# A times t as two 64-row matmuls, each with its own partitions and PSUM bank

**Profile.** The page is one execution under the profiler, slowest core; times in us unless marked ns, Lnnn a source line. Parts: engine busy times, 40 slices in busy tenths (PEclk is TensorE's granted clock), DMA queues, the critical chain, the costliest instruction groups (busy, mean ns, idle before and its releaser), DMA issues. The chain is left out here.

```text
span 1370.0 us, 24203 instructions
## 1 busy us (share of the span) xinstructions
PE 1347.3 (98%) x8145; PEld 1177.5 (86%) x8145; DVE 1240.3 (91%) x1624; ACT 894.6 (65%) x1414; POOL 99.2 (7%) x122
## 2 busy tenths in 40 slices
PE   8999999999999999999999999999999999999997
PEld 7999988888888888888888888888888888888897
DVE  7898889899988999989999899998999989989985
ACT  5445567676676766776667766667666676576663
POOL 1100001100011000110011100110001100011000
PEclk9999999999999999999999999999999999999999
DMA  9987779998799987999889997899879998799943
GB/s 308 275 258 267 282 253 268 296 281 294 239 299 266 306 284 239 290 288 306 282 229 304 268 312 265 244 291 279 305 263 258 289 284 304 256 268 263 263 141 123
DMA packets 111802, 369.63 MB, mean 270 GB/s; under 512 B 12096, under 2 KB 24384, under 8 KB 111680
## 3 DMA queue, kind: packets, MB, share of 16 engines
q1 hardware_dynamic: 95840, 310.42, 63.9%
q0 software_dynamic: 15552, 56.63, 23.4%
q10 hardware_dynamic: 288, 1.05, 0.2%
HBM read 305.14 MB, written 62.91 MB: 269 GB/s over the span
## 5 line engine op out<-in xcount | busy, mean ns | idle before, releaser
L1213 PE MATMUL tb<-form,w_hi 128*128 128x512 f32 x3072 | 774.5, 394 | 5.9 <-DVE nu L886 4.3
L570 ACT ACTIVATE w_hi<-w_raw 128x1024 fp32r<-128x1024 f32 x448 | 475.0, 1060 | 424.0 <-PE tb L1213 344.7
L1213 PEld LDWEIGHTS tb<-form,w_hi 128*128 128x128 f32 x3072 | 555.9, 189 | 135.2 <-issue 19.3
L889 DVE TENSOR_TENSOR w_lo<-w_raw,w_hi 128x1024 fp32r<-128x1024 f32 x448 | 547.1, 1221 | 101.5 <-ACT w_hi L570 97.6
L1226 PEld LDWEIGHTS tb<-form,w_lo 128*128 128x128 f32 x3584 | 485.0, 190 | 30.8 <-DVE w_lo L889 0.6
L1226 PE MATMUL tb<-form,w_lo 128*128 128x256 f32 x3584 | 500.1, 282 | 0.2
L886 DVE TENSOR_TENSOR w_raw<-w_raw 128x1024 f32<-128x1024 f32 x204 | 248.3, 1217 | 0.0
L1221 PE MATMUL tb<-form,w_hi 128*128 128x256 f32 x1021 | 135.3, 286 | 4.0 <-DVE form L889 2.3
L1221 PEld LDWEIGHTS tb<-form,w_hi 128*128 128x128 f32 x1021 | 128.7, 194 | 7.7 <-ACT tb L570 3.0
L868 POOL DMA_DIRECT2D w_raw<-wT x52 | 47.0, 921 | 772.8 <-DVE w_lo L889 736.6
L889 DVE TENSOR_TENSOR form<-kept,form 128x1024 fp32r<-128x1024 f32 (+2 forms) x82 | 91.2, 1114 | 3.3 <-ACT form L570 3.2
(11 more groups left out here) (59 smaller groups left out, 535.3 us busy)
## 6 DMA issues: line engine op xcount, KB each, us to landing
w_raw<-wT SPq DMA_DIRECT2D x396, 512.0 KB, 5.6
kept<-xT SPq DMA_DIRECT2D x66, 512.0 KB, 6.3
outT<-y SPq DMA_DIRECT2D x56, 512.0 KB, 6.3
outT<-y POOLq DMA_DIRECT2D x56, 512.0 KB, 7.5
w_raw<-wT POOLq DMA_DIRECT2D x52, 512.0 KB, 8.1
x_first<-xT SPq DMA_DIRECT2D x46, 512.0 KB, 6.2
a_raw<-aT SPq DMA_DIRECT2D x56, 128.0 KB, 5.3
outT<-kept SPq DMA_DIRECT2D x16, 256.0 KB, 2.6
```

The lines of the kernel that those rows point to most:

```text
L570: return nc.scalar.activation(out, in_, COPY)
L889: return nc.vector.tensor_tensor(out, a, b, SUB)
L1213: last = nc.tensor.matmul(pair_bank(g), weights, form[f][:, k * TOKENS:(k + 1) * TOKENS], start=begins, stop=False, skip_group_check=True)
```

**Old kernel.**

| | before |
|---|---|
| median of three runs | 1370.86 us |
| the profiled execution's own time | 1371.61 us |
| span of the profiled execution | 1370.0 us |
| PE busy | 1347.3 us (98%), 8145 matmuls |
| PEld busy (weight loads, beside PE) | 1177.5 us (86%) |
| DVE (VectorE) busy | 1240.3 us (91%) |
| ACT (ScalarE) busy | 894.6 us (65%) |
| DMA busy share from 200 to 1280 us | 0.92 |
| granted TensorE clock, whole span | 0.997 of full speed |
| A times t by two matmuls (L1169) | 112 matmuls, 35.3 us busy |
| split of a: ScalarE, VectorE | 56 each, 408 and 423 ns (medians) |

**Reference program.**

```python
def _L0_cond_ref(x, weight, adapter_ids):
    w = weight[adapter_ids]
    return jnp.einsum('bsi,boi->bso', x, w)

def _L1_cond_ref(x, A, B, adapter_ids):      # RANK = 16, SCALING = 1
    Bx = jnp.einsum('bni,bri->bnr', x, B[adapter_ids])
    return jnp.einsum('bnr,bor->bno', Bx, A[adapter_ids]) * SCALING

x = x + _L0_cond_ref(x, L0_cond_weight, itok_B_3_7)
x = x + _L1_cond_ref(x, L1_cond_A, L1_cond_B, itok_B_3_7)
```

**Modification.**

`fold` now fills all 128 rows of t: the sum with a minus sign in the first 16 rows of every 32, with a plus sign in the other 16. a comes in a second layout, `aH`, half as wide: partitions 0 to 63 hold the first half of a's row, 64 to 127 the second half. Each of the two matmuls contracts over its own 64 partitions and writes its own bank of `ta`. VectorE's split of a is one `scalar_tensor_tensor` over 128x128 instead of a subtraction over 64x256: a times a 0/1 column (`lo_rows`) minus the high part. `fold` is made in the middle of the first batch instead of at the start, with eight additions instead of four. The code of the last batch's A times t is the same as before.

```diff
-        a_raw = [sb(f"a_raw{i}", 2 * P, f32) for i in range(2)]
-        a_parts = sb("a_parts", 2 * P, f32r)
+        a_raw = [sb(f"a_raw{i}", P, f32) for i in range(2)]
+        a_parts = sb("a_parts", P, f32r)
+        lo_rows = sb("lo_rows", 1, f32)
...
             def load_a(who, j):
-                sp.dma_start(a_raw[j % 2][:, :], aT[bass.ds(who, 1), j, :, :]
+                sp.dma_start(a_raw[j % 2][:, :], aH[bass.ds(who, 1), j, :, :]
...
-            fold_rows = fold[:, :].rearrange("p (q z r) -> p q z r", q=4, z=2)[:, :, 0, :]
-            nc.gpsimd.memset(fold[:, :], 0.0).then_inc(fold_ready, 1)
-            pool.wait_ge(eye_ready, 1)
-            for q in range(4):
-                pool.wait_ge(fold_ready, q + 1)
-                nc.gpsimd.tensor_tensor(fold_rows, fold_rows, eye_block(q), ADD).then_inc(fold_ready, 1)
+            def make_fold():
+
+                nc.gpsimd.memset(fold[:, :], 0.0).then_inc(fold_ready, 1)
+                for z in range(2):
+                    rows = fold[:, :].rearrange("p (q z r) -> p q z r", q=4, z=2)[:, :, z, :]
+                    for q in range(4):
+                        pool.wait_ge(fold_ready, 4 * z + q + 1)
+                        nc.gpsimd.tensor_tensor(rows, rows, eye_block(q), ADD if z else SUB).then_inc(fold_ready, 1)
...
+                    if b == 0 and u == 36:
+                        pool.wait_ge(eye_ready, 1)
+                        make_fold()
...
             def split_a(b, j):
                 dve.wait_ge(a_hi_ready, b * OT + j + 1)
-                sub(a_parts[HALF:P, :], a_raw[j % 2][HALF:P, :], a_parts[HALF:P, :]).then_inc(a_ready, 1)
+                if b * OT + j == 0:
+                    dve.wait_ge(lo_rows_ready, 1)
+                nc.vector.scalar_tensor_tensor(a_parts[:, :], a_raw[j % 2][:, :], lo_rows[:, 0:1], a_parts[:, :],
+                                               mybir.AluOpType.mult, SUB).then_inc(a_ready, 1)
...
+                    if first and u == 36:
+                        nc.vector.tensor_reduce(lo_rows[:, 0:1], eye[:, :].rearrange("p (q z r) -> p q z r", q=4, z=2)[:, :, 1, :],
+                                                mybir.AxisListType.XY, ADD).then_inc(lo_rows_ready, 1)
...
                 if b == 0:
-                    pe.wait_ge(fold_ready, 5)
+                    pe.wait_ge(fold_ready, 9)
...
                 for h in range(2):
-                    last = nc.tensor.matmul(ta[:, h * TOKENS:(h + 1) * TOKENS], a_parts[:, h * P:(h + 1) * P],
-                                            t_parts[:, :], start=True, stop=True)
+                    rows = slice(h * HALF, (h + 1) * HALF)
+                    last = nc.tensor.matmul(ta[:, h * TOKENS:(h + 1) * TOKENS], a_parts[rows, :], t_parts[rows, :],
+                                            start=True, stop=True)
```

More of the change, by code:

```diff
@@ L252, in x_hi_op, with low_rank_chain @@
     return 14 * b + 8 + X_HIS[name] + (4 if X_HIS[name] > 6 else 3) * piece
-def low_rank_chain(nc, ids, xT, wT, bT, aT, outT):
+def low_rank_chain(nc, ids, xT, wT, bT, aT, aH, outT):
     f32, f32r = mybir.dt.float32, mybir.dt.float32r
@@ L312, in low_rank_chain @@
         seeded, seed_evicted = sem("seeded"), sem("seed_evicted")
-        fold_ready = sem("fold_ready")
+        fold_ready, lo_rows_ready = sem("fold_ready"), sem("lo_rows_ready")
         t_gathered, t_summed = sem("t_gathered"), sem("t_summed")
@@ L1326 @@
     }
+    h_rows = lay(L1_cond_A, (ADAPTERS, 2, OT, P, RANK), (0, 2, 1, 4, 3), (ADAPTERS, OT, 2, RANK, P))
+    arrays["aH"] = np.ascontiguousarray(np.broadcast_to(h_rows[:, :, :, None], (ADAPTERS, OT, 2, COPIES // 2, RANK, P))
+                                        ).reshape(ADAPTERS, OT, P, P)
     nc = bacc.Bacc("TRN2", target_bir_lowering=False, num_devices=1, dynamic_dma_scratch_size=2048)
```

**Estimate beforehand.** The prediction took TensorE, busy 98% of the span, to bound the kernel. It summed 1370.9 us + 5.6 us for 56 dearer pairs - 1 us of waits given back to about 1375 us, range 1359 to 1381 us.

**After the run.** New time over old: 1.0063, so slower.

The changed kernel takes 1379.26 us (median of 4 runs, 1379.02 to 1379.86), the kernel before 1370.6 us beside it (1369.54 to 1371.06): a ratio of 1.0063 (95% interval 1.0051 to 1.0075), slower by 8.7 us. The profiled execution took 1379.86 us, with a span of 1378.3 us and a granted TensorE clock of 0.995 of full speed. The clock was 1.00 in both kernels from 200 to 1280 us, where nearly all of the changed code runs.

The account below looks back on a forecast made before the run.

Parts of the forecast that it names:

- three close cases: Chances for the whole kernel: faster by over 0.2% 0.39, within 0.2% 0.20, slower by over 0.2% 0.41.
- The sum: Whole kernel: 1370.9 us, plus 5.6 us for 56 dearer pairs, minus 1 us of TensorE's waits, about 1375 us.
- That TensorE bounds the kernel here, and lighter work beside it gives next to nothing: At A times t TensorE is busy 98% without gaps; savings beside it give back perhaps 1 us.
- That the halves overlap: At A times t, the two 64-row matmuls run side by side, a pair streaming in 0.22 us.
- That going in and out costs as much as around the product of B and y, 0.34 us: At A times t, entering and leaving the 64-row form costs 0.34 us, since its weights can't be loaded ahead.
- The stream of 0.86 us in that sum: At B times y on 32-column parts: streaming estimated at some 0.86 us of the 1.20 us a unit takes extra.
- the estimate's four: At B times y: its streaming estimated as four passes of 0.23 us less overhead.
- the 0.56 us of the sum: Cost of a 64-row pair at A times t: 0.22 + 0.34 us, 0.10 us more than now.
- The term: At A times t: 0.10 us more per pair, 56 times, 5.6 us in all.
- That about 1 us comes back: Beside TensorE, smaller splits, halved loads and fold needed a batch later give back perhaps 1 us of its few waits.
- The split itself: Splits of a, on half the columns: 408 and 423 ns now, perhaps 0.13 us less each.
- The strongest case against: At A times t: row halves need no change of form, weights load ahead, a pair costs 0.25 us; 1359 us.

**Why the prediction was right in its main mechanism and short by half in its size.**

The prediction was 1375 us, slower by over 0.2% as the likeliest of three close cases, with a range of 1359 to 1381 us; measured were 1379.26 us against 1370.6 us. That it was slower at all was forecast with a chance of 0.41 against 0.39 for faster: the direction was nearly a toss-up, and the wide range covered both. The sum forecast 4 to 5 us more, and 8.7 us came.

**The main cause.** A pair of 128-row matmuls (one row of tiles of A times t) cost 0.46 us of TensorE's time, and TensorE, busy 98% of the span, sets the time. As two 64-row matmuls the same product costs 0.62 us: they do run side by side, but TensorE goes from 128-row work to 64-row work and back in each of 56 places, and that passage costs about 0.4 us beside the stream (the time in which the 512 columns pass through, 0.21 to 0.24 us by the runs). Around it the weight loads no longer start ahead: before, 0.12 and 0.23 us ahead of their matmuls, now together with them. With two pairs in each place instead of one, the second pair added only 0.24 us, so it is the passage that is dear and not the 64-row pair. With only the rows put back to 128 the kernel took 1371.95 us instead of 1379.26 us, with everything else of the change in it.

- **That TensorE bounds the kernel here, and lighter work beside it gives next to nothing.** Right. VectorE was 9.5 us less busy, ScalarE 6.0 us, and 3.7 MB less were read (301.47 against 305.14 MB); the kernel with all of this and 128-row matmuls took 1371.95 us, no faster than before.
- **That the halves overlap.** Right. With one of the two left out the kernel took 1379.47 us, as with both; with both on the same rows, where the second followed the first (0.66 us for the group instead of 0.42 us), 1389.93 us.
- **That going in and out costs as much as around the product of B and y, 0.34 us.** Right in kind, and here is the step that was mis-sized. Around the product of B and y, a group of 32-column matmuls side by side, the 0.34 us are 0.09 us of late start (the prediction read 0.08; the rows give 1.04 - 0.95), 0.11 us in the unit behind and about 0.14 us in the group itself beyond its stream. The stream of 0.86 us in that sum was an estimate, and the trace bears it out: the 128-row float32 matmul of the same 512 columns with the summing matrix lengthens its unit by 0.86 us (3.65 us from 197.95 to 201.60 us, less 2.79 us). It is 3.7 times the 0.23 us of one matmul of the pair before, near the estimate's four. Around the 64-row pair the first two are again 0.09 and 0.11 us, but the group takes 0.42 us for a stream put at 0.22 us, so 0.20 us beyond it: 0.62 us together instead of the 0.56 us of the sum. No run shows the 0.34 us for the 64-row form; they show 0.40 us in its place. The missing 0.06 us fits the exposed weight load: 128 columns took 183 ns here, 32 columns 106 to 109 ns in the product that was the model. That this is the whole of the difference is argued from these durations and not isolated by a run. The term was 56 x 0.10 = 5.6 us by the sum, and measures 56 x 0.167 = 9.3 us.
- **That about 1 us comes back.** The size was right by luck (1.0 us), the reason wrong. It was put down to less work beside TensorE. Once in each of six batches a unit waits for ScalarE to fill a bank; with the lighter splits and 128-row matmuls it still took 3.30 to 3.31 us, against 3.31 to 3.33 us before, while with the change it takes 3.16 to 3.17 us. It shrinks by nearly what TensorE is held up in the one place of A times t some 5 us ahead of it: 0.17 us more there and 0.16 us less here with the change, 0.38 and 0.37 us with both matmuls on the same rows, 0.41 and 0.40 us with the pair issued twice. That is time TensorE would have waited anyway, not work saved.
- **The split itself.** It was put at 0.13 us less on each engine. ScalarE's went from 408 to 301 ns, VectorE's only from 423 to 345 ns: it is now a scalar_tensor_tensor on 128x128, while a plain float32 tensor_tensor of that size took 284 ns in the same kernel. It lies beside TensorE; with it and the 128-row matmuls the kernel was within 1.3 us of the one before.
- **The strongest case against**, that 64-row matmuls need no change of form and a pair costs 0.25 us (1359 us), fell: a pair costs 0.62 us, and neither its first weight load nor the next group's starts more than 2 ns ahead of its matmul.

**What to carry to other kernels.**

Matmuls on half the rows among 128-row work pay, by these numbers, only if enough of them stand together. Here each passage into that form and back costs about 0.4 us beside the stream (0.62 us less a stream of 0.21 to 0.24 us), while a pair side by side saves one stream of 0.23 us; by an estimate from these numbers two pairs in one place would about break even (0.86 against 2 x 0.46 us), and four would gain (0.62 + 3 x 0.24 = 1.34 against 1.84 us). Read such a change from start to start of the groups around it, and from whether the weight loads still start ahead of their matmuls; the busy time of the group itself fell by 7.6 us while the kernel became 8.7 us slower. The 64 rows of zeros that the 128-row matmuls worked through cost less here than the change of form that was to save them (0.46 against 0.62 us a pair).

**What the runs showed of the hardware that was not expected.**

A single 64-row matmul between 128-row ones is dearer than two 128-row ones: 0.62 against 0.46 us.

GpSimd's additions for the summing matrix became far longer when they were moved from the start into the first batch. First the kernel before, then the kernel after:

```profile
L856 POOL TENSOR_TENSOR fold<-fold,eye 128x64 f32<-128x64 f32 x4 | 1.3, 318 | 0.4 <-POOL fold L852 0.2
```

```profile
L859 POOL TENSOR_TENSOR fold<-fold,eye 128x64 f32<-128x64 f32 x8 | 14.0, 1746 | 0.6
```

The first started at 1.8 us and the last at 3.0 us before; after, at 95.1 and 108.3 us, with single ones between 324 and 4999 ns for the same shape. Their starts were 0.4 us apart before and 1.9 us apart on average after. From 95 to 108 us VectorE is busy for 12.54 of 13 us; that it is what holds GpSimd up was not tried. It held nothing up, as the matrix is first loaded into TensorE at 198.5 us.
